# Attention with a gated mixture layer on eight cores: order of the V weights at the start, and how the norm bound is summed

### Which function is being tuned?

```python
xn = layernorm(x)                                  # x: (4, 2048, 4096), no scale or shift
q, k = rope(xn @ wq + bq), rope(xn @ wk + bk)      # 32 query heads, 8 key heads, 128 wide
v = xn @ wv + bv
s = softmax(q @ k.T / sqrt(128)) @ v
z = sparsemax(xn @ W_router.T + b_router)          # 8 experts
h = einsum("bsd,edr->bser", xn, lora_A)            # rank 16
g = xn @ W_base.T + b_base + einsum("bser,bse,ero->bso", h, z, lora_B)
out = x + s * silu(g)
```

### What does the change do?

The V weights lie by key head, 1 MB each, and their four loads alternate with those of the first four x tiles; the V products of the first three tiles are done in strips of 128 columns as the pieces land, over four PSUM banks instead of two. The low-rank product moves to banks 0 and 1, and its weights are loaded later. A first square root on a constant is put ahead of everything on ScalarE. In the norm bound, VectorE turns the squares in blocks of 32x32 and sums each row of a block; TensorE then multiplies 16 columns by a tiled identity (four 32x32 identities in each direction), and VectorE takes the maximum, spreads it over 32 columns, turns it and takes the maximum again. The product and the maximum stand one step later.

```diff
-ROPE_NM, ROPE_MX = at_step(ROPES, 7), at_step(ROPES, 8)
+ROPE_PT, ROPE_NM, ROPE_MX = at_step(ROPES, 6), at_step(ROPES, 8), at_step(ROPES, 9)
...
-            e.dma_start(out=xs[1], in_=xb[128:256, :]).then_inc(s_x[1], 16)
-            for i in range(4):
-                e.dma_start(out=wv3[:, 8 * i:8 * i + 8, :].rearrange("p fc c -> p (fc c)"),
-                            in_=wvp[:, 4096 * i:4096 * (i + 1)]).then_inc(s_wv[i], 16)
+            wv_load(0)
+            x_load(1)
+            wv_load(1)
             for t in range(2, NT):
                 e.wait_ge(s_tr, 4 * (t - 1))
-                e.dma_start(out=xs[t % 2], in_=xb[128 * t:128 * t + 128, :]).then_inc(s_x[t % 2], 16)
-                if t == 4:
+                x_load(t)
+                if t < 4:
+                    wv_load(t)
+                if t == 8:
                     e.dma_start(out=law3.rearrange("p fc c -> p (fc c)"), in_=law).then_inc(s_law, 16)
...
-                if t >= 2:
+                if t == 4:
+                    vadd(0)
+                    vadd(1)
+                if t >= 4:
                     vadd(t - 2)
...
                 if r >= 1:
-                    e.wait_ge(s_nrm, r)
+                    e.wait_ge(s_prt, r)
                 e.tensor_copy(qsw[0:64, :], qraw[64:128, :])
...
+            def norm_part(r, ends):
+                e.wait_ge(s_sq, r + 1)
+                if ends:
+                    e.wait_ge(s_res, ends)
+                if r >= 1:
+                    e.wait_ge(s_prt, r)
+                if r >= 2:
+                    e.wait_ge(s_nrm, r - 1)
+                e.transpose(turned, qsw)
+                e.drain()
...
+                    e.reduce_sum(part[:, 16 * (r % 2):16 * (r % 2) + 16], turned.rearrange("p (b j) -> p b j", j=32),
+                                 axis=AX).then_inc(s_prt, 1)
+
+            def norm_max(r, ends):
...
+                e.reduce_max(nmx[:, r % 2:r % 2 + 1], bank[7][:, 0:16], axis=AX).then_inc(s_nmax, 1)
+
+                e.drain()
+                e.tensor_copy(wide, nmx[:, r % 2:r % 2 + 1].to_broadcast([128, 32]))
+                e.drain()
+                e.transpose(wideT, wide)
+                e.drain()
                 if kind == "K":
-                    e.reduce_max(kmx[:, b:b + 1], bank[7][:], axis=AX).then_inc(s_nmax, 1)
+                    e.reduce_max(kmx[:, b:b + 1], wideT, axis=AX)
...
+            e.activation(c_scr[:], c_eps[:], AF.Sqrt, bias=c_eps[:], scale=1.0)
...
-            def value(t):
+            def value(t, k, n):
                 e.wait_ge(s_tev, 4 * t + 4)
-                if t >= 2:
-                    e.wait_ge(s_vadd, t - 1)
+                e.wait_ge(s_wv[k + n - 1], 16)
+                if t >= 4:
+                    e.wait_ge(s_vadd, t - 3)
                 for fc in range(32):
-                    if t == 0 and fc % 8 == 0:
-                        e.wait_ge(s_wv[fc // 8], 16)
-                    mm = e.matmul(bank[4 + t % 2][:], tile_of(t)[:, fc, :], wv3[:, fc, :], start=fc == 0, stop=fc == 31)
-                mm.then_inc(s_v, 1)
+                    mm = e.matmul(bank[4 + t % 4][:, 128 * k:128 * (k + n)], tile_of(t)[:, fc, :],
+                                  wv4[:, k:k + n, fc, :], start=fc == 0, stop=fc == 31)
+                if k + n == 4:
+                    mm.then_inc(s_v, 1)
...
             turn(0)
-            for t in range(NT):
+            value(0, 0, 1)
+            turn(1)
+            value(1, 0, 1)
+            value(0, 1, 1)
+            value(1, 1, 1)
+            turn(2)
+            value(2, 0, 1)
+            value(2, 1, 1)
+            value(0, 2, 1)
+            value(1, 2, 1)
+            value(2, 2, 1)
+            turn(3)
+            value(0, 3, 1)
+            value(1, 3, 1)
+            value(2, 3, 1)
+            value(3, 0, 4)
+            for t in range(4, NT):
+                if t == 4:
+                    turn(4)
                 if t + 1 < NT:
                     turn(t + 1)
-                value(t)
+                value(t, 0, 4)
...
                 for r in ROPE_NM.get(st, ()):
-                    e.wait_ge(s_sq, r + 1)
+                    e.wait_ge(s_prt, r + 1)
...
-                    e.matmul(bank[7][:], c_one[:], qsw, start=True, stop=True).then_inc(s_nrm, 1)
+                    e.matmul(bank[7][:, 0:16], c_m32[:], part[:, 16 * (r % 2):16 * (r % 2) + 16],
+                             start=True, stop=True).then_inc(s_nrm, 1)
```

More of the change, by code:

```diff
@@ L124, in build_nc @@
     i128 = nc.dram_tensor("i128", [128, 128], F32, kind="ExternalInput").ap()
+    m32 = nc.dram_tensor("m32", [128, 128], F32, kind="ExternalInput").ap()
     out = nc.dram_tensor("out", [64, 128, 512], F32, kind="ExternalOutput").ap()
@@ L133, in build_nc @@
         c_id = SB("c_id", [128, 128], BF16)
-        c_one = SB("c_one", [128, 128], BF16)
+        c_m32 = SB("c_m32", [128, 128], BF16)
         c_bq = SB("c_bq", [128, NH], F32)
@@ L138, in build_nc @@
         c_eps = SB("c_eps", [128, 1], F32)
+        c_scr = SB("c_scr", [128, 1], F32)
         kmx = SB("kmx", [128, 4], F32)
+        part = SB("part", [128, 32], BF16)
+        nmx = SB("nmx", [128, 2], F32)
         kmax2 = SB("kmax2", [128, 2], F32)
@@ L165, in build_nc @@
         ych = [b16(36864 + 1024 * i, 512) for i in range(4)]
+        turned, wide, wideT = b16(45056, 512), f32(46080, 32), f32(46208, 32)
         ubuf, tbuf, prod = f32(40960, 512), f32(43008, 512), f32(45056, 512)
@@ L170, in build_nc @@
         kt = [b16(55808, 2048), b16(59904, 2048)]
-        wv3 = b16(0, 16384).rearrange("p (fc c) -> p fc c", c=512)
+        wv4 = b16(0, 16384).rearrange("p (k fc c) -> p k fc c", k=4, c=128)
         xs = [b16(32768, 4096), b16(40960, 4096)]
@@ L185, in build_nc @@
         sem = lambda n: es.enter_context(nc.semaphore(n))
-        s_cst, s_id, s_law, s_cs = sem("s_cst"), sem("s_id"), sem("s_law"), sem("s_cs")
+        s_cst, s_id, s_m32, s_law, s_cs = sem("s_cst"), sem("s_id"), sem("s_m32"), sem("s_law"), sem("s_cs")
         s_x = [sem("s_x0"), sem("s_x1")]
@@ L195, in build_nc @@
         s_tr, s_v, s_lg, s_fill, s_s, s_av = sem("s_tr"), sem("s_v"), sem("s_lg"), sem("s_fill"), sem("s_s"), sem("s_av")
+        s_prt = sem("s_prt")
         s_nrm, s_htr = sem("s_nrm"), sem("s_htr")
@@ L210, in _, with x_load, wv_load @@
         def _(e):
-            e.dma_start(out=xs[0], in_=xb[0:128, :]).then_inc(s_x[0], 16)
+            def x_load(t):
+                e.dma_start(out=xs[t % 2], in_=xb[128 * t:128 * t + 128, :]).then_inc(s_x[t % 2], 16)
+            def wv_load(k):
+                e.dma_start(out=wv4[:, k, :, :].rearrange("p fc c -> p (fc c)"),
+                            in_=wvp[:, 4096 * k:4096 * k + 4096]).then_inc(s_wv[k], 16)
+            x_load(0)
             e.dma_start(out=c_id[:], in_=i128).then_inc(s_id, 16)
-            e.dma_start(out=xs[1], in_=xb[128:256, :]).then_inc(s_x[1], 16)
-            for i in range(4):
-                e.dma_start(out=wv3[:, 8 * i:8 * i + 8, :].rearrange("p fc c -> p (fc c)"),
-                            in_=wvp[:, 4096 * i:4096 * (i + 1)]).then_inc(s_wv[i], 16)
+            e.dma_start(out=c_m32[:], in_=m32).then_inc(s_m32, 16)
+            wv_load(0)
+            x_load(1)
+            wv_load(1)
             for t in range(2, NT):
                 e.wait_ge(s_tr, 4 * (t - 1))
-                e.dma_start(out=xs[t % 2], in_=xb[128 * t:128 * t + 128, :]).then_inc(s_x[t % 2], 16)
-                if t == 4:
+                x_load(t)
+                if t < 4:
+                    wv_load(t)
+                if t == 8:
                     e.dma_start(out=law3.rearrange("p fc c -> p (fc c)"), in_=law).then_inc(s_law, 16)
@@ L269, in _ @@
             e.memset(vt4[:, :, :, 128:130], 2.0)
-            e.memset(c_one[:], 1.0)
             e.memset(c_half[:], 0.5)
@@ L277, in vadd @@
                     e.wait_ge(s_cst, 64)
-                e.tensor_tensor(vt4[:, t, :, 0:128], bank[4 + t % 2][:].rearrange("p (k c) -> p k c", c=128),
+                e.tensor_tensor(vt4[:, t, :, 0:128], bank[4 + t % 4][:].rearrange("p (k c) -> p k c", c=128),
                                 bvrow.rearrange("p (k c) -> p k c", c=128), ALU.add).then_inc(s_vadd, 1)
@@ L299, in _ @@
                 e.wait_ge(s_lg, t + 1)
-                e.tensor_tensor(z3[:, t, :], bank[6 + t % 2][:, 128:136], c_br[:], ALU.add)
-                e.tensor_copy(htok[:, 128 * t:128 * t + 128], bank[6 + t % 2][:, 0:128]).then_inc(s_lev, 1)
+                e.tensor_tensor(z3[:, t, :], bank[t % 2][:, 128:136], c_br[:], ALU.add)
+                e.tensor_copy(htok[:, 128 * t:128 * t + 128], bank[t % 2][:, 0:128]).then_inc(s_lev, 1)
             tau_b = tau.unsqueeze(2).to_broadcast([128, 16, 8])
@@ L380, in rope @@
                 e.tensor_tensor(dst, qraw, qsw, ALU.add).then_inc(s_rope, 1)
-            def norm_max(r):
+            def norm_part(r, ends):
[8 more added lines that the diff above has]
+                e.drain()
```

(32 more changed lines are left out.)

### Where does the old version spend its time?

One profiled execution on the slowest core, in us unless ns is written; L12 is line 12 of the kernel. 1 busy time (PEld: TensorE's weight loads), 2 busy tenths in 40 slices (PEclk: granted clock), 3 DMA queues, 4 the chain that ended last, 5 costly groups with the idle time before them and its releaser, 6 DMA issues.

```text
span 1765.3 us, 45531 instructions; the slowest of 8 cores (1747.3 to 1765.3 us)
## 1 busy us (share of the span) xinstructions
PE 1705.8 (97%) x17760; PEld 1192.5 (68%) x17760; DVE 572.5 (32%) x1437; ACT 894.5 (51%) x1332; POOL 85.0 (5%) x192
## 2 busy tenths in 40 slices
PE   3689999999999999999999999999999999999998
PEld 2345484868568686767586868585686767677777
DVE  3567526222232323231322222222313232323232
ACT  2234302454455656554455555544555565655566
POOL 1000000000000000000000000000000000000000
PEclk9888889999999999999999999999999999999999
DMA  9765251122232222221222222222222222222200
GB/s 152 116 99 96 48 90 25 39 50 46 46 61 52 56 50 52 51 56 38 49 52 50 52 50 52 50 52 52 58 48 56 52 51 50 52 50 51 50 31 32
DMA packets 30158, 99.90 MB, mean 57 GB/s; under 512 B 3840, under 2 KB 5888, under 8 KB 22656
## 3 DMA queue, kind: packets, MB, share of 16 engines
q0 software_dynamic: 8640, 62.10, 21.9%
q1 hardware_dynamic: 21312, 34.89, 6.1%
HBM read 142.29 MB, written 16.78 MB: 90 GB/s over the span
## 4 chain that ended last, share of the span: by engine, by line
PE 94%; DMA 3%; DVE 1%; issue 1%; ACT 0%; DVEq 0%; ACTq 0%; POOLq 0%
PE pb L545 31%; PE pb L541 27%; PE pb L557 13%; PE pb L573 12%; PE pb L506 6%; DMA ar<-xb 3%; PE pb L519 2%; PE pb L496 2%; PE pb L584 1%; DVE ar L285 1%; DVE ar L293 0%; ACT ar L453 0%; DVEq L286 0%; ACT L437 0%; DVE ar L287 0%
## 5 line engine op out<-in xcount | busy, mean ns | idle before, releaser
L453 ACT ACTIVATE ar<-pb,cneg 128x512 bf16<-128x512 f32 x1024 | 702.3, 687 | 620.4 <-PE pb L573 610.4
L545 PE MATMUL pb<-xnt,ar 128*128 128x512 bf16 x2560 | 639.5, 380 | 0.0
L541 PE MATMUL pb<-ar,xnt 128*128 128x128 bf16 x8192 | 551.0, 219 | 0.1
L541 PEld LDWEIGHTS pb<-ar,xnt 128*128 128x128 bf16 x8192 | 505.8, 98 | 57.3
L545 PEld LDWEIGHTS pb<-xnt,ar 128*128 128x128 bf16 x2560 | 250.2, 98 | 247.7 <-issue 6.0
L573 PE MATMUL pb<-ar 128*128 128x512 bf16 x1024 | 388.1, 379 | 0.0
L557 PE MATMUL pb<-vt,ar 128*128 128x129 bf16 x4096 | 379.2, 220 | 1.6 <-ACT ar L453 1.6
L557 PEld LDWEIGHTS pb<-vt,ar 128*128 128x128 bf16 x4096 | 288.5, 98 | 112.9 <-issue 2.3
L506 PE MATMUL pb<-ar,xnt 128*128 128x512 bf16 x512 | 134.6, 429 | 6.5 <-DMA ar<-wvp 6.5
L392 DVE TENSOR_REDUCE qmx<-pb 128x1 f32<-128x512 f32 x64 | 44.2, 691 | 231.4 <-PE pb L584 231.4
L506 PEld LDWEIGHTS pb<-ar,xnt 128*128 128x128 bf16 x512 | 54.4, 108 | 79.1 <-issue 64.7
(11 more groups left out here) (64 smaller groups left out, 660.3 us busy)
## 6 DMA issues: line engine op xcount, KB each, us to landing
ar<-wblk POOLq DMA_DIRECT2D x36, 1056.0 KB, 11.1
ar<-xb POOLq DMA_DIRECT2D x16, 1024.0 KB, 10.1
ar<-xr SPq DMA_DIRECT2D x64, 256.0 KB, 2.6
out<-ar SPq DMA_DIRECT2D x64, 256.0 KB, 2.8
ar<-wvp POOLq DMA_DIRECT2D x4, 1024.0 KB, 33.3
ar<-law POOLq DMA_DIRECT2D x1, 1088.0 KB, 17.8
ar<-bbr SPq DMA_DIRECT2D x16, 64.0 KB, 8.2
ar<-cosf POOLq DMA_DIRECT2D x1, 512.0 KB, 15.1
```

Source lines behind the costliest of these rows:

```text
L453: e.activation(exps[n % 4], bank[n % 3][:], AF.Exp, bias=cneg[:, u % 8:u % 8 + 1], scale=RSC).then_inc(s_exp, 1)
L541: mm = e.matmul(ps[:, 128 * (j // 33):128 * (j // 33) + 128], tile_of(t)[:, fc, :] if fc < 32 else hwT[:, 128 * t:128 * t + 128], wt[:, 12 ...
L545: mm = e.matmul(ps[:], wt[:, 128 * j:128 * j + 128], xn4[:, b, j, :], start=j == 0, stop=j == 31)
```

### How long did it take before?

| | |
|---|---|
| time, median of 3 runs | 1766.45 us (1766.03 to 1767.64) |
| the profiled execution: time, span | 1766.91 us, 1765.3 us |
| span of the 8 cores | 1747.3 to 1765.3 us |
| busy: TensorE, VectorE, ScalarE | 97%, 32%, 51% |
| chain that ended last: TensorE, DMA | 94%, 3% |
| TensorE busy, 0 to 20, 20 to 40, 40 to 50, 50 to 60, 60 to 70 us | 0, 11.79, 5.23, 0, 8.06 us |
| TensorE busy, 70 to 100, 100 to 150 us | 22.06, 50.00 us |
| granted clock, 70 to 100, 100 to 150, 400 to 800 us | 0.95, 0.80, 1.00 |

### What was predicted before the run?

TensorE was taken to bound the kernel almost everywhere, so only work taken off it or its idle time at the start could pay: 10 us (start) plus 12 us (norms), 1766.4 - 22 = about 1744 us, range 1730 to 1757.

### What happened to the run time?

New time over old: 0.9915, so faster.

The changed kernel takes 1751.65 us, the median of its runs, against 1766.45 us before: 0.9915 of the time, 95% interval 0.9899 to 0.9931. The profiled execution after took 1751.65 us, with a span of 1750.1 us on core 2 and 1727.3 to 1750.1 us over the eight cores. One of the five executions of each kernel ran in a slower state (2056.59 us before, 2013.93 us after); the medians here and in the experiments are over all executions, the ratios and their intervals leave such executions out.

A forecast was written before the change was run, and what follows sets the result against it.

The forecast's parts named there:

- the start: Opening, TensorE waiting 46.4 us for normalized tiles: fewer V weight pieces ahead of the third tile's load should save 10 us.
- the norms: Norm bound's 80 products: 16 columns in place of 512 should save 12 us, as the next weight load is less hidden.
- their saving: TensorE's 80 norm products: about 221 ns each falls to at most 61 ns, 80 x 160 ns = 13 us.
- The step that failed: Norm bound: added turning, summing and copying run on VectorE, 32% busy, with two steps before TensorE needs the sums.
- The mechanism: Opening: with two V weight pieces ahead instead of four, the third tile lands about 13 us earlier.
- The way to the other side: VectorE's longer queue delays 64 blocks some 0.5 us each, 10 us lost to clock: 1786 us; chance of slower 0.05.
- The clock: Granted clock, 0.80 from 100 to 150 us, may shift with the denser start, by several us either way.

### Why was the prediction right in kind, and which term was mis-sized?

The forecast was 1744 us (1730 to 1757), 22 us less than before: 10 us from the start and 12 us from the norms. It came to 1751.65 us, 14.8 us less. Three stages show why; two lines of the kernel bound them, the first projection of K and Q and the first block of scores. Up to the first projection 8.5 us were won (257.4 to 248.9 us, on the cores that set the time). From there to the last score, the norm product, with 16 columns in place of 512, shortened a stage that TensorE bounds throughout by 13.1 us (1438.5 to 1425.4 us). Between the two, in the run-in, VectorE's queue took 6.5 us back (58.9 to 65.4 us): that is the main cause of the shortfall, and it comes with the norms. Together that is -15.1 us. So start and norms brought about the same in the end: 8.5 and 6.6 us here, and run one by one on another chip 0.32% and 0.26% of the time, 5.6 and 4.5 us. On a third chip the whole change took 0.9938 of the time before, 10.9 us less.

**The norms were priced at 12 us, and their saving at 13.** The saving on TensorE was right: 13.1 us over the 73 of the 80 products that come after the first score, 180 ns each, where 160 ns were forecast. (The spacings that follow make 188 ns each, 13.7 us, less one wait of 0.6 us.) Before, the next product started 216 ns after the norm product; with 16 columns it starts 28 ns after, so even the 61 ns of a 128-column product was too high a price. The Trainium skill ("TensorE: Matmul & The Clock Gate", section "Wait — 56ns, not 53.3ns?") states a floor of about 25 ns from one matmul to the next however few the columns; the trace, with 28 ns, agrees.

**The step that failed is that VectorE, 32% busy and two steps ahead, could carry the added work unseen.** That share is a mean over the whole span, and the two steps were taken for slack. In the run-in VectorE also does the eight rounds of the sparsemax, about 2.2 us each, and a rotation for every projection. The change added 1.4 us of turning and summing per projection. Where two rounds of the sparsemax fell between two sums, one sum followed the other after 9.1 us, in which VectorE waited for nothing, while TensorE needs 7.07 us per projection; TensorE waited 5 to 7 us in all for the sums. With the norms alone changed the run-in was 64.3 us, with the start alone 57.6 us, so the norms cause it. With half the rounds left out it was 58.5 us, and with the product three steps later 59.0 us; these two kernels took 0.9907 and 0.9908 of the time before, where the two halves of the change, each run alone on the same chip, make 0.9942 together. Whether a backlog on VectorE or too short a distance to the product is the better name for it is not settled, since less work and more distance each took most of it away.

**The start was priced at 10 us.** The mechanism was as forecast: with two pieces of the V weights ahead of it in place of four, the third tile was there 11.8 us earlier (13 forecast), and a wait of 4.29 us came ahead of the seventh tile, for the reason that had been named: the fifth tile is turned behind the fourth tile's V products, so its buffer is refilled later. With the fifth tile turned first, the seventh was turned 8.5 us earlier on the core that was compared. Two things were left out. The strips put each of the first three tiles' first V product right behind its own turning, and TensorE waited 5.4 us for ScalarE's copies; and the first square root, put ahead, took 1.28 us of table load out of the first tile's way. How much of either stays in the time no run shows. At the first projection 8.5 us were left on the cores with the lower clock, and 11.6 us on the others (245.4 to 233.8 us). On a chip where every core had the full clock for most of the time, the start alone gave 5.6 us of the time. The spread over the cores of one execution is about 10 us there (229.7 to 239.3 us), so the term is known to a few us only.

**The way to the other side did not come about.** It was that VectorE's longer queue would delay the finishing of each block by half a us at 64 blocks. The wait of the products with V is 1.6 us in all, before and after. In the stage of the scores the 1.4 us that VectorE does more per norm cost TensorE one wait of 0.6 us; with the product three steps later that stage was 0.9 us shorter.

**The clock** was left as several us either way. On the slowest core it was 0.80 before and 0.77 after from 100 to 150 us, and 0.81 in both from 150 to 200 us, so it shifted little there. Where it counts is the comparison of cores and chips: on the first chip six cores before and four after ran the opening at about 0.8, and the slowest core sets the time. In the same execution those cores reached the first projection 12.0 us later than the others before, and 15.1 us later after. On the two other chips every core ran the opening at the full clock for most of the time, and the kernel before took 1748.67 and 1750.13 us there.

### What carries over to other kernels?

Work moved from the engine that bounds the time to one with a low mean busy share is free only where that engine's queue has room: count its work per iteration with the pauses between its instructions, stage by stage, against that of the bounding engine, and look for anything that queues ahead of the moved work for a while. Where the crowded stretch is short, a larger distance between producer and consumer (here three steps) does as well as less work. A matmul that serves only to sum over partitions costs by its columns: summing most of the way elsewhere and leaving 16 columns took its share of TensorE from 216 ns to 28 ns, at 1.4 us of VectorE.

### What did the runs show of the hardware?

Turning 128x512 bf16 in blocks of 32x32 took VectorE 711 ns, a little more than summing it (686 ns), and no less than the maximum of 512 columns that it replaced (691 ns).

In the opening some cores had a granted clock of 0.81, between TensorE's two levels of 1.2 and 2.4 GHz, while others of the same execution had 1.00. Core 2 and core 0 of the changed kernel (a stretch, its length, then busy us of TensorE, its weight load, VectorE, ScalarE and GpSimd, the granted clock, DMA share, GB/s):

```profile
150.00:200.00 50.00, 50.00 (x312) 26.89 (x311) 33.62 (x59) 18.24 (x23) 1.58 (x3) 0.81 0.45 82
```

```profile
150.00:200.00 50.00, 48.44 (x340) 26.20 (x338) 31.41 (x54) 19.98 (x24) 1.58 (x3) 1.00 0.36 64
```

At 0.81 TensorE is busy throughout; at 1.00 it has gaps, in which it waits for normalized tiles (1.6 us in this stretch) and VectorE for their loads (2.9 us), so part of what the clock gives is lost again to loads. On core 0 before, 0.81 held for some 160 us and then gave way to 1.00, with TensorE busy throughout both stretches; what ended it no run shows:

```profile
110.00:270.00 160.00, 160.00 (x1227) 99.36 (x1226) 81.58 (x173) 40.94 (x50) 6.34 (x12) 0.81 0.46 80
275.00:400.00 125.00, 125.00 (x1153) 80.30 (x1151) 49.11 (x139) 58.20 (x87) 6.55 (x15) 1.00 0.20 40
```

In each of these two executions the cores came in pairs: before, on one die, cores 4 and 5 had a mean of 0.977 and 0.975 and cores 6 and 7 had 0.989. The Trainium skill ("TensorE: Matmul & The Clock Gate", section "Seeing it yourself") states a third ratio of 81.2% to which a limiter takes a whole die. The row's 0.81 agrees with the ratio; that it holds for a whole die is not what these cores show, and on the two other chips no core of a profiled execution had a mean clock under 0.988.

In the run-in the clock fell for a moment on some cores. With the change run again on a third chip, core 1 had a granted clock of 0.50, the 1.2 GHz level, from 268.6 to 270.6 us, shortly after TensorE had waited 1.95 us for a sum, and 32 products took 8.75 us in place of 7.07:

```profile
266.81 8.75 PE L612 MATMUL pb<-xnt,ar 128*128 128x512 bf16 x32 [0.15 <-issue]
```

The next sum was then waited for no more: that core waited 5.2 us in four waits, core 0 of the same execution 7.0 us in five at the full clock, and the run-in of both was 64.4 us. That the wait brought the clock down is likely but not shown.
